# Exponents' right side, zero fill and query squares on ScalarE; gated weights made in the attention loop; element 0 first in the early stages

### What does this kernel compute?

```python
mod = silu(c) @ wmod                       # sa, ca, ga, sb, cb, gb: (16, 256) each
ga = (2*(ga >= 0) - 1) * max(|ga|, 0.25)   # gb likewise
h = layernorm(x) * (1 + ca) + sa
# retention of h, 16 heads of 16, chunks of 64 tokens
q, k, v = rmsnorm(h @ Wq), rmsnorm(h @ Wk), rmsnorm(h @ Wv)
g, gt = h @ Wg, log_sigmoid(h @ Wgt) / 16
bc = cumsum(gt within the chunk); B = its last value
A = (q k^T) * tril(exp(bc_i - bc_j))
o = A v + (q * exp(bc)) S ;  S' = exp(B) S + (k * exp(B - bc))^T v
x = x + ga * ((silu(g) * rmsnorm(o)) @ Wo)
h = layernorm(x) * (1 + cb) + sb
r, kk = sigmoid(xr @ W_r^T), relu(xk @ W_k^T)**2   # xr, xk mix h with h of the token before
x = x + gb * (r * (kk @ W_v^T))
```

### What was edited?

The whole of `arg_rhs` is built on ScalarE, one head per instruction (mask plus a bias column), spread over the early stages. ScalarE also zeroes `q_diag` of element 0, squares the queries straight from PSUM (VectorE adds the halves), and copies the gates between the halves of the partitions. The gate product moves to VectorE, fused with its maximum; `gate` gets memory of its own. The gated weights are made after the first attention unit instead of before the loop. The order list places element 0's logits and queries ahead of element 1's modulation, and `Wgt` is loaded ahead of `x` of element 1.

```diff
+    def rhs(*heads):
+        return [(("arg_constants", h), 0) for h in heads]
-    order = [("norm1_stats", 0), ("norm1", 0), ("norm1_stats", 1), ("first_modulation", 0), ("logit_weights", 0),
-             ("norm1", 1)]
-    order += both("modulate1") + [(("round_weights", n), 0) for n in (0, 1, 3, 2)]
-    order += both("decay_logits") + [("second_modulation", 0)] + both("arg_constants", "queries")
-    order += both(*parts("decay_parts", range(2)), "raw_gates", *parts("decay_parts", range(2, 7)), "decay_sums")
-    order += both("keys") + [("head_constants", 0), ("gate_copies", 1),
...
+    order = [("norm1_stats", 0), ("norm1", 0), *rhs(0, 1, 2), ("first_modulation", 0), ("norm1_stats", 1),
+             ("logit_weights", 0), ("modulate1", 0), (("round_weights", 0), 0), ("norm1", 1), ("decay_logits", 0),
+             ("modulate1", 1), (("round_weights", 1), 0), ("queries", 0), ("decay_logits", 1), *rhs(3),
+             ("queries", 1), ("second_modulation", 0), (("round_weights", 3), 0), *rhs(4, 5)]
+    order += both(*parts("decay_parts", range(2))) + [(("round_weights", 2), 0)] + both("raw_gates")
+    order += rhs(6, 7) + both(*parts("decay_parts", range(2, 7)), "decay_sums")
+    order += [("keys", 0), *rhs(8, 9), ("keys", 1), *rhs(10, 11, 12), ("head_constants", 0), ("gate_signed", 0),
+              ("query_sums", 0), ("query_sums", 1), ("values", 0), *rhs(13, 14, 15), ("values", 1)]
...
-    order += [("gated_outputs", 0), ("decay_products", 0), ("gated_outputs", 1), ("chunk_products", 0),
+    order += [("decay_products", 0), ("chunk_products", 0),
...
-    between = {0: [("silu_size", 0), ("silu_exp", 0)], ...
+    between = {0: ["gated_outputs", ("silu_size", 0), ("silu_exp", 0)], ...
...
+        gate = each("gate", [P, 2 * D])
-        gate = [state[e][:].rearrange("p a e n -> p (a e n)") for e in range(B)]
...
+            sp.dma_start(w_gt16[:], load_rows(Wgt)).then_inc(wgt_loaded, 16)
             sp.dma_start(x_buf[1][:], x_tiles[1]).then_inc(x_loaded[1], 16)
-            sp.dma_start(w_gt16[:], load_rows(Wgt)).then_inc(wgt_loaded, 16)
...
-            rhs_constants(g, slice(HPH, HEADS), rhs_const)
-            g.memset(q_diag[0], 0.0).then_inc(q_zeroed[0], 1)
+            g.tensor_copy(head_bias[:], head_sel[:, ::DH]).then_inc(pool_const, 1)
...
-                    g.tensor_tensor(q_sq[e][:, half], qT[e][:, half], qT[e][:, half],
-                                    ALU.mult).then_inc(qsq_ready[e], 1)
-                g.tensor_tensor(q_sum[e], q_sq[e][:, 0], q_sq[e][:, 1], ALU.add).then_inc(qsq_ready[e], 1)
...
-                    g.tensor_tensor(gate[0], gate_sign, gate_size, ALU.mult).then_inc(gate_step, 1)
...
+            a.activation(q_diag[0].rearrange("p h n -> p (h n)"),
+                         zero[:].to_broadcast([P, HPH * T]), ACT.Copy).then_inc(q_zeroed[0], 1)
+
+            def arg_constants(_, h):
+                act.wait_ge(pool_const, const_count["exponents' rows"])
+                a.activation(arg_rhs[:, h, :].rearrange("p (n c) -> p n c", c=CHUNK),
+                             mask_rhs[:].unsqueeze(1).to_broadcast([P, CHUNKS, CHUNK]), ACT.Identity,
+                             bias=head_bias[:, h:h + 1]).then_inc(rhs_const, 1)
...
+                a.activation(q_sq[e], banks(e, 0), ACT.Square).then_inc(sq_ready[e], 1)
...
+            def gate_copies(e):
+                act.wait_ge(gate_step, 2)
+                for rows in element_rows:
+                    a.activation(gate[1][rows, :], gate[0][element_rows[1], :], ACT.Copy).then_inc(gate_step, 1)
+                act.wait_ge(gate_step, 4)
+                a.activation(gate[0][element_rows[1], :], gate[0][element_rows[0], :], ACT.Copy).then_inc(gate_step, 1)
...
-            def arg_constants(e):
-                dve.wait_ge(pool_const, const_count["exponents' rows"])
-                for h in range(HPH // B * e, HPH // B * (e + 1)):
-                    rhs_constants(v, slice(h, h + 1), rhs_const_dve)
...
+            def gate_signed(_):
+                v.scalar_tensor_tensor(out=gate[0][:], in0=gate_size, scalar=2 * MIN_GATE, in1=gate_sign, op0=ALU.max,
+                                       op1=ALU.mult).then_inc(gate_step, 1)
+            def query_sums(e):
+                v.tensor_tensor(q_sum[e], q_sq[e][:, 0], q_sq[e][:, 1], ALU.add).then_inc(qsq_ready[e], 1)
...
-                    dve.wait_ge(gated_ready[e], 2)
                     v.tensor_tensor_scan(state[e][:].rearrange("p a e n -> p (a e n)"),
```

More of the change, by code:

```diff
@@ L52, in parts @@
         return [(stage, n) for n in numbers]
-    order = [("norm1_stats", 0), ("norm1", 0), ("norm1_stats", 1), ("first_modulation", 0), ("logit_weights", 0),
-             ("norm1", 1)]
-    order += both("modulate1") + [(("round_weights", n), 0) for n in (0, 1, 3, 2)]
-    order += both("decay_logits") + [("second_modulation", 0)] + both("arg_constants", "queries")
-    order += both(*parts("decay_parts", range(2)), "raw_gates", *parts("decay_parts", range(2, 7)), "decay_sums")
-    order += both("keys") + [("head_constants", 0), ("gate_copies", 1),
-                             ("values", 0), ("values", 1), ("key_decays", 0), (("value_copies", 0), 0),
+    def rhs(*heads):
+        return [(("arg_constants", h), 0) for h in heads]
@@ L61, in stage_order @@
+    order += rhs(6, 7) + both(*parts("decay_parts", range(2, 7)), "decay_sums")
+    order += [("keys", 0), *rhs(8, 9), ("keys", 1), *rhs(10, 11, 12), ("head_constants", 0), ("gate_signed", 0),
+              ("query_sums", 0), ("query_sums", 1), ("values", 0), *rhs(13, 14, 15), ("values", 1)]
+    order += [("key_decays", 0), (("value_copies", 0), 0),
                              (("value_copies", 1), 0), (("value_copies", 0), 1), ("key_tails", 0),
-                             (("value_copies", 1), 1), ("key_tokens", 0), ("scale_logs", 0), ("key_scale", 0),
@@ L63, in stage_order @@
-                             ("gate_products", 0), ("gates", 0), ("key_decays", 1), ("gate_copies", 0),
+                             (("value_copies", 1), 1), ("gate_copies", 1), ("key_tokens", 0), ("scale_logs", 0), ("key_scale", 0),
+                             ("gate_products", 0), ("gates", 0), ("key_decays", 1),
                              ("key_tails", 1), ("key_tokens", 1), ("scale_logs", 1), ("key_scale", 1),
                              ("gates", 1), ("gate_products", 1)]
-    order += [("gated_outputs", 0), ("decay_products", 0), ("gated_outputs", 1), ("chunk_products", 0),
+    order += [("decay_products", 0), ("chunk_products", 0),
@@ L73, in stage_order @@
     units = 8
-    between = {0: [("silu_size", 0), ("silu_exp", 0)], 1: [("silu_log", 0)], 2: [("silu_gate", 0), ("silu_size", 1)],
+    between = {0: ["gated_outputs", ("silu_size", 0), ("silu_exp", 0)], 1: [("silu_log", 0)], 2: [("silu_gate", 0), ("silu_size", 1)],
                3: [("heads_out", 0), "query_eps", ("silu_exp", 1)], 4: [("silu_log", 1)],
@@ L150, in adaln_block @@
         head_sel = sb("head_sel", [P, D], BF16)
+        head_bias = sb("head_bias", [P, HEADS])
         head_sel_neg = sb("head_sel_neg", [P, HEADS], BF16)
@@ L264, in adaln_block @@
         keep_ready = sem("chunk_keep_ready")
-        rhs_const_dve = sem("arg_rhs_constants_0")
+        sq_ready = sems("query_squares")
         head_const = sem("head_constants")
@@ L401, in splits_before @@
             return 2 * HALVES if e in SPLIT_RECEPTANCE else HALVES
[L403 to L409, removed]
         def place_states(copy, e, q, halves):
@@ L506, in decay_sums @@
             def decay_sums(e):
-                sp.wait_ge(rhs_const, 1)
-                sp.wait_ge(rhs_const_dve, HPH)
+                sp.wait_ge(rhs_const, HEADS)
                 sp.wait_ge(split_step[e], SPLIT_DONE)
@@ L553, in _ @@
                     select(mask_rhs[r:r + 32, :], ALU.is_ge, 0.0, -(HEADS + 1), [[0, CHUNK]], 1)
+            pool.wait_ge(pool_const, made[0])
+            g.tensor_copy(head_bias[:], head_sel[:, ::DH]).then_inc(pool_const, 1)
+            made[0] += 1
             const_count["exponents' rows"] = made[0]
-            pool.wait_ge(pool_const, made[0])
-            rhs_constants(g, slice(HPH, HEADS), rhs_const)
-            g.memset(q_diag[0], 0.0).then_inc(q_zeroed[0], 1)
-            pool.wait_ge(rhs_const, 1)
-            pool.wait_ge(q_zeroed[0], 1)
             for r, first in MASK_ROWS:
@@ L577, in _ @@
             const_count["all"] = made[0]
-            def queries(e):
-                pool.wait_ge(qT_ready[e], 1)
-                for half in range(HALVES):
-                    g.tensor_tensor(q_sq[e][:, half], qT[e][:, half], qT[e][:, half],
-                                    ALU.mult).then_inc(qsq_ready[e], 1)
-                pool.wait_ge(qsq_ready[e], 2)
-                pool.wait_ge(split_step[e], 2)
-                g.tensor_tensor(q_sum[e], q_sq[e][:, 0], q_sq[e][:, 1], ALU.add).then_inc(qsq_ready[e], 1)
-            def raw_gates(e):
-                if e == 0:
```

(32 more changed lines are left out.)

### What does the profiler show before the change?

One profiled execution on the slowest core, in us unless ns is written; L12 is line 12 of the kernel. 1 busy time (PEld: TensorE's weight loads), 2 busy tenths in 40 slices (PEclk: granted clock), 3 DMA queues, 4 the chain that ended last, 5 costly groups with the idle time before them and its releaser, 6 DMA issues.

```text
span 156.1 us, 3751 instructions; the slowest of 8 cores (153.7 to 156.1 us)
## 1 busy us (share of the span) xinstructions
PE 122.0 (78%) x1239; PEld 85.7 (55%) x1239; DVE 127.1 (81%) x229; ACT 76.3 (49%) x161; POOL 61.2 (39%) x69
## 2 busy tenths in 40 slices
PE   1873398999995059890865999969989995999990
PEld 0260355886794057650643656645657752756990
DVE  5579988999999998899997588991645999799363
ACT  5310047944452034768169598982744143646500
POOL 5699866129995000297500009914000012020060
PEclk9975559999999556999699999999999999998888
DMA  2899981088440059000000111200036000000015
GB/s 64 228 272 323 259 289 51 4 274 263 64 72 0 17 176 301 8 4 0 0 0 0 35 42 21 50 9 4 0 94 179 0 0 0 0 4 4 0 67 202
DMA packets 11411, 13.21 MB, mean 85 GB/s; under 512 B 1952, under 2 KB 8192, under 8 KB 11392
## 3 DMA queue, kind: packets, MB, share of 16 engines
q1 hardware_dynamic: 11392, 12.97, 29.1%
HBM read 5.79 MB, written 1.05 MB: 44 GB/s over the span
## 4 chain that ended last, share of the span: by engine, by line
PE 46%; DVE 23%; issue 19%; ACT 6%; DMA 3%; DVEq 1%; SPq 0%; ACTq 0%
PE ps L1093 8%; PE ps L1040 7%; PE ps L865 6%; PE ps L1132 5%; DVE x_buf L1210 4%; DMA x_buf<-in_L_attn_x 3%; PE ps L1060 3%; PE ps L1104 2%; PE ps L1083 2%; PE ps L974 2%; DVE v_pairs L381 2%; PE ps L1024 2%; DVE kv_scale_log L1319 2%; DVE ln_stats L1201 2%; ACT x_buf L780 2%
## 5 line engine op out<-in xcount | busy, mean ns | idle before, releaser
L1040 PE MATMUL ps<-q_diag,k_buf 128*64 128x256 f32 x128 | 17.6, 401 | 0.0
L1392 DVE TENSOR_TENSOR x_buf<-ps,x_buf 128x512 f32<-128x512 f32 x16 | 10.9, 689 | 5.5 <-ACT x_buf L780 2.7
L852 PE MATMUL ps<-chunk_keep 128*128 128x512 bf16 x35 | 12.3, 512 | 3.5 <-DVE chunk_keep L1169 3.5
L780 ACT ACTIVATE x_buf<-ps,kv_scale_log 128x256 f32<-128x256 f32 x32 | 12.6, 477 | 4.3 <-PE ps L1024 4.3
L626 POOL TENSOR_TENSOR late<-late 128x512 f32<-128x512 f32 x4 | 5.5, 1391 | 20.7 <-ACT late L769 20.7
L392 POOL TENSOR_TENSOR q_diag<-k_buf 128x512 f32<-128x512 f32 x2 | 2.7, 1327 | 27.7 <-ACT k_buf L807 27.7
L582 POOL TENSOR_TENSOR x_buf<-late 128x512 f32<-128x512 f32 x4 | 9.9, 2504 | 6.3 <-ACT late L691 6.3
L1210 DVE TENSOR_SCALAR x_buf<-x_buf,ln_mv,rstd 128x256 f32<-128x256 f32 x8 | 11.3, 1468 | 0.8 <-ACT rstd L665 0.8
L1060 PE MATMUL ps<-x_buf,v_pairs 128*32 128x64 f32 x256 | 8.1, 224 | 4.2 <-DVE x_buf L1392 2.5
L1040 PEld LDWEIGHTS ps<-q_diag,k_buf 128*64 128x64 f32 x128 | 8.2, 142 | 4.1 <-issue 0.4
L1060 PEld LDWEIGHTS ps<-x_buf,v_pairs 128*32 128x32 f32 x256 | 5.3, 109 | 8.8 <-issue 8.8
(11 more groups left out here) (192 smaller groups left out, 359.7 us busy)
## 6 DMA issues: line engine op xcount, KB each, us to landing
q_diag<-chunk_decay SPq DMA_DIRECT2D x1, 2048.0 KB, 8.7
state_diags<-chunk_decay SPq DMA_DIRECT2D x1, 1792.0 KB, 8.3
x_buf<-in_L_attn_x SPq DMA_DIRECT2D x2, 512.0 KB, 7.1
state_diags<-in_L_wmod SPq DMA_DIRECT2D x2, 512.0 KB, 8.4
v_pairs<-chunk_decay SPq DMA_DIRECT2D x1, 1024.0 KB, 8.8
state_diags<-in_L_attn_x SPq DMA_DIRECT2D x2, 512.0 KB, 5.1
out<-k_buf SPq DMA_DIRECT2D x3, 256.0 KB, 2.3
state_diags<-in_L_wmod SPq DMA_DIRECT2D x2, 256.0 KB, 7.6
```

Of the source, the lines that this page charges most:

```text
L780: a.activation(probs[e][:, u % 2, cols], bank(e, 2)[:, cols], ACT.Exp, scale=1.0 / GATE_NORM, bias=kv_scale_log[e][:, c, t:t + 1]).then_in ...
L852: mm(dst, chunk_keep[:, 0:P], chunk_keep[:], start=True, stop=True)
L1040: last = mm(pair_scores(e, 0, c, parity), kT[e][:, half, cols], q_diag[e][:, parity::2, cols], start=True, stop=True)
L1392: v.tensor_tensor(part, bank(e, 0), part, ALU.mult).then_inc(probs_ready[e], 1)
```

### How fast was the old version?

| | |
|---|---|
| median of 3 runs | 158.26 us (157.8 to 158.29) |
| profiled execution, slowest core | 156.1 us span; cores 153.7 to 156.1 |
| busy share of the span | TensorE 78%, VectorE 81%, ScalarE 49%, GpSimd 39% |
| 8 to 20 us | TensorE 6.1 of 12 us, VectorE 11.2, ScalarE 0.5, GpSimd 11.0; granted clock 0.67, then 0.50 |
| 20 to 50 us | TensorE 28.3 of 30 us, VectorE 29.1, ScalarE 16.7, GpSimd 20.0 |
| 50 to 56 us | TensorE 0.6 of 6 us, VectorE 5.6, ScalarE 0.2, GpSimd 0 |
| 75 to 105 us | TensorE 25.5 of 30 us, VectorE 25.6, ScalarE 22.9, GpSimd 9.0 |
| the four key-scale operations (L1319) of element 0 | 0.75 us in all, at 61.4 us |
| zero fill of `v_pairs` on ScalarE (L653, 2048 elements per partition) | 1.91 us, from 3.2 us on |

### What was predicted before the run?

Up to the attention loop VectorE, stretched by GpSimd, was taken to bound the kernel. About minus 13 us by the loop's start, with plus 2 and plus 1 given back, made minus 10 to 11: 147.8 us, range 143.5 to 152.5.

### What happened to the run time?

The kernel now needs 4.6% less time.

| | before | after |
|---|---|---|
| median of 4 runs | 158.11 us (157.8 to 158.29) | 150.78 us (150.54 to 152.15) |
| ratio, 95% interval | | 0.9539 (0.9496 to 0.9583) |
| profiled span, slowest core | 156.1 us (core 7) | 149.0 us (core 0) |
| profiled spans of the 8 cores | 153.7 to 156.1 us | 144.3 to 149.0 us |

A forecast was written before the change was run, and what follows sets the result against it.

The forecast's parts named there:

- The first term: Before the loop: without GpSimd's two operations the transposes begin near 13 us instead of 18.12, minus 5 us.
- The wait for the value copies: Before the loop: TensorE's 6.31 us wait for the value copies mostly goes, minus 5 us.
- The key-scale stage: At 65 to 72 us: element 1's four key-scale operations, 3.77 us against element 0's 0.75, speed up; minus 3 us, neighbours more.
- ScalarE's load and the lower clock: Before the loop: ScalarE's 16 head operations, some 9 us, and earlier projections meeting a granted clock of 0.50; plus 2 us.
- The gated weights in the loop: Beside the loop, where VectorE is 85% busy, the gated weights now run; plus 1 us.
- The phases behind the loop: After the attention loop: untouched by the change, so no gain or loss was counted.
- The other side that was named: ScalarE becomes the chain before the loop, GpSimd slows VectorE inside it beyond the saving: 160 us; slower overall had chance 0.03.

### Why was the prediction right in direction and 3 us too large?

**Main cause.** GpSimd's 7.03 us build of half the exponents' right side, and the 3.51 us memset behind it, held one normalisation on VectorE for 8.9 us on the slowest core (5.8 us at least on every core), where its neighbours took 0.4. With these two operations alone moved to ScalarE, the kernel took 152.23 us against 157.79; with them alone put back into the changed kernel, it took 154.80 against 150.78. They are worth 5.6 us by the first and 4.0 by the second. The rest of the change (order, VectorE's own half, query squares, gated weights) nets 1.4 us on top of them and 3.0 without them.

**The first term, the transposes 5 us earlier, had the right cause and was read from one core.** The prediction held that they would begin near 13 us instead of 18.12. They began at 16.40 us on the slowest core, 1.7 earlier, and at 14.24 on average over the cores, 3.9 earlier. In the kernel before, all eight cores began the transposes at 18.1 us whatever their loads did, because the block ended at the same moment on each. With the block gone, each core starts as its own loads allow (11.45 to 16.40 us). On the slowest core the normalisations were done at 13.00 us, but TensorE had begun the modulation's matmuls, which wait for their weights, only at 11.34 us (8.91 on the core that the forecast was read from), and had these and its clock-keeping matmuls to do first. Nor does the slowest core's 1.7 us give the price: the two GpSimd operations are worth 4.0 to 5.6 us.

**The wait for the value copies, minus 5 us, was right.** TensorE's 6.31 us became 1.43, or 4.9 less.

**The key-scale stage, minus 3 us and some for its neighbours, had the right cause and was too small.** From the end of the value copies to the chunk products of element 1 it was 14.5 us before and 9.1 after, or 5.4 less; the four key-scale operations alone went from 3.77 to 0.75.

**ScalarE's load and the lower clock, plus 2 us, came out as 1.2, and elsewhere.** From the first transposes to the end of the value projections TensorE took 30.7 us before and 31.9 after. The prediction placed the lower clock on the projections. On the slowest core it fell on the gate product: 3.55 us for four matmuls that took 1.88 before, in a stretch (32 to 38 us) at a granted clock of 0.72. Four cores took 3.1 to 3.6 us for that product and the other four 1.96; why is not shown. ScalarE's 16 head operations took 10.4 us (9 forecast), of which one wait of 0.86 us before the value copies shows on VectorE.

**The gated weights in the loop, plus 1 us, was mis-sized, and a good half of the missing 3 us lies here.** They cost 2.65 us: made to wait for the state copies of element 1, they left the kernel at 148.13 us. The prediction took VectorE's 85% busy share over 30 us as the price. The products in fact stood at the loop's start, in a stretch where TensorE waits for VectorE: its wait for the state copies was 3.44 us, and 0.32 on a core of the kernel with the products made later. Put back ahead of the loop they gave 150.20 us, so in either place they cost about as much. Right behind the wait TensorE also ran at a lower clock (0.81 from 77 to 86 us on the slowest core; a group of score matmuls took 1.98 us, 1.08 before). Of the 10.8 us gained by the chunk products, 3.7 were gone when element 1's first attend began and 4.9 at the loop's last attend.

**The phases behind the loop, held to be untouched, gave 1.2 us back.** On the slowest core the last projections took 10.3 us before, at a granted clock of 0.81 to 0.84 (138 to 150 us), and 9.0 after, at 1.00 (132 to 144 us). No term of the prediction had this, and why the clock differed is not shown.

Summed on the slowest core, the prediction had minus 11 by the start of the loop, the core shows minus 10.8; that these agree is partly luck, as the first term was 3.3 too large and the key-scale term 2.4 too small. Inside the loop it had plus 1 and the core shows plus 4.9, of which the gated weights are 2.65 and the rest was not run apart; behind the loop it had nothing, against minus 1.2. ScalarE's wait for a zero fill (2.64 us) looked like a second cost in the loop. Started earlier, that fill left the time at 151.19 us, and with the gated weights delayed as well 147.50 us against 148.13, within the spread, so no cost of its own is shown for it.

The other side that was named, ScalarE as the new chain and 160 us, did not come: ScalarE is busy 62% of the span, 92.2 us, and mostly fills gaps it had.

### What carries over to other kernels?

When a VectorE group's mean is far above that of the same operation elsewhere, look at its longest instruction and at what GpSimd ran at that moment; one instruction of 8.9 us among three of 0.4 is a block, and moving the GpSimd work away is worth the path, not the busy time. A stall that ends at the same moment on every core hides how their loads differ, so size its removal on all cores: here the transposes came 1.7 us earlier on the slowest core and 3.9 on average, and taking the block away was worth 4.0 to 5.6. Before GpSimd work is moved, list the stretches where VectorE is waited for, and give it a wait that keeps it out of all of them: here one added wait gave 2.65 us.

### What did the hardware show that was not expected?

- A waiting VectorE instruction did not get in between two GpSimd instructions queued back to back: one normalisation, begun 1.7 us into a 7.03 us operation, stood through the rest of it and through a 3.51 us memset, and ended 0.14 us behind the memset.
- Tiny VectorE operations were hit as hard as large ones: a 64 x 4 key-scale operation of 161 ns took up to 1196 beside the gated weights.
- VectorE copies out of PSUM were not hit. The 16 value copies took 7.22 us in the kernel after with GpSimd idle, and 7.22 us with the gated weights beside their end. The probabilities' product, with one operand in PSUM, stayed at 0.68 to 0.69 us beside them. The layer norm's statistics were not hit either: 1.40 us for four beside the 7.03 us operation (core 1 before) and 1.39 behind it.
- GpSimd's own times moved too: a gated product took 1.27 us, and 2.19 beside VectorE's scan.
